# Load order, the place of the softmax divisions, sigmoid by tanh, and one DMA for mask rows, in a fused cross-attention and mixture-of-experts kernel

**Profiler page.** One profiled execution on the slowest core, in us unless ns is written; L12 is line 12 of the kernel. 1 busy time (PEld: TensorE's weight loads), 2 busy tenths in 40 slices (PEclk: granted clock), 3 DMA queues, 4 the chain that ended last, 5 costly groups with the idle time before them and its releaser, 6 DMA issues.

```text
span 100.1 us, 2625 instructions; the slowest of 8 cores (98.3 to 100.1 us)
## 1 busy us (share of the span) xinstructions
PE 80.5 (80%) x1074; PEld 60.9 (61%) x1074; DVE 62.8 (63%) x149; ACT 57.9 (58%) x103; POOL 54.8 (55%) x44
## 2 busy tenths in 40 slices
PE   5911899898209958999999998978997978999950
PEld 5900688776208744655665765666766857788740
DVE  4062537996056348799899789704205867797961
ACT  0501469269026257575888997799970039998000
POOL 7100064788400003999999999999999600445000
PEclk9995569999955599999999999999999999999998
DMA  2979451746899999600001465346000000000000
GB/s 52 290 183 298 150 156 51 202 109 121 149 363 197 197 213 337 209 26 8 0 10 18 192 211 182 100 154 205 7 0 0 7 0 0 0 7 0 0 0 23
DMA packets 5220, 11.07 MB, mean 111 GB/s; under 512 B 593, under 2 KB 2865, under 8 KB 5210
## 3 DMA queue, kind: packets, MB, share of 16 engines
q1 hardware_dynamic: 4506, 10.30, 38.0%
q10 hardware_dynamic: 704, 0.62, 2.8%
HBM read 7.79 MB, written 0.06 MB: 78 GB/s over the span
## 4 chain that ended last, share of the span: by engine, by line
PE 49%; DMA 14%; DVE 14%; ACT 9%; SPq 6%; issue 5%; ACTq 1%; DVEq 0%
PE pv L549 11%; PE ring L496 10%; PE st L529 8%; DMA early<-in_early 8%; DMA mask_raw<-in_mask 7%; SPq L258 6%; PE ring L662 4%; DVE max_part L763 3%; PE st L419 3%; PE st L645 3%; ACT hid L392 2%; PE misc L662 2%; PE pv L662 2%; ACT keys L335 2%; ACT L392 1%
## 5 line engine op out<-in xcount | busy, mean ns | idle before, releaser
L763 DVE TENSOR_REDUCE max_part<-ring 112x1 f32<-112x512 f32 (+1 forms) x48 | 31.1, 675 | 6.1 <-PE ring L496 5.9
L377 ACT ACTIVATE probs<-st 128x896 f32<-128x896 f32 x24 | 21.6, 916 | 5.1 <-PE st L529 4.9
L496 PE MATMUL ring<-keys,qrs 121*112 121x512 f16 (+1 forms) x48 | 19.4, 412 | 5.9 <-DVE max_part L763 5.3
L966 POOL TENSOR_TENSOR w_pair<-w_raw,w_pair 128x1024 f16<-128x1024 f32 x9 | 19.2, 2132 | 0.7
L549 PE MATMUL pv<-probs,v_ext 128*32 128x112 f32 (+1 forms) x384 | 14.2, 265 | 0.5 <-DVE sums L782 0.5
L529 PE MATMUL st<-qrs,keys 121*128 121x112 f16 x192 | 13.5, 213 | 1.0 <-ACT qrs L366 1.0
L529 PEld LDWEIGHTS st<-qrs,keys 121*128 121x128 f16 x192 | 11.3, 100 | 4.2 <-ACT qrs L366 1.4
L496 PEld LDWEIGHTS ring<-keys,qrs 121*112 121x112 f16 x48 | 6.2, 131 | 10.9 <-DVE max_part L763 6.6
L917 POOL TENSOR_TENSOR qrs<-queries,any_key 121x448 f16<-121x448 f16 x3 | 3.3, 1105 | 14.8 <-DVE any_key L712 14.7
L549 PEld LDWEIGHTS pv<-probs,v_ext 128*32 128x32 f32 (+1 forms) x384 | 8.5, 109 | 4.7 <-issue 3.8
L923 POOL COPY keys<-keys 57x3000 f16<-57x3000 f16 x2 | 5.4, 2682 | 10.6 <-DVE keys L735 10.6
(11 more groups left out here) (133 smaller groups left out, 110.4 us busy)
## 6 DMA issues: line engine op xcount, KB each, us to landing
w_raw<-in_w SPq DMA_DIRECT2D x9, 512.0 KB, 4.0
keys<-k_pair SPq DMA_DIRECT2D x4, 375.0 KB, 10.1
keys<-k_pair SPq DMA_DIRECT2D x8, 128.0 KB, 2.4
mask_raw<-in_mask SPq DMA_DIRECT2D x2, 375.0 KB, 7.1
ctx_in<-in_ctx SPq DMA_DIRECT2D x1, 750.0 KB, 9.3
ctx_in<-in_ctx SPq DMA_DIRECT2D x2, 256.0 KB, 3.6
keys<-k_pair SPq DMA_DIRECT2D x4, 119.0 KB, 3.2
late<-in_late SPq DMA_DIRECT2D x1, 287.0 KB, 6.4
```

Source lines behind the costliest of these rows:

```text
L377: nc.scalar.activation(probs[:, u % NPROB, :, :], st[:, u % 2, :, 0:UW], ACT.Exp).then_inc(s["exps_done"], 1)
L496: nc.tensor.matmul(ring[0:QW, g % 2, 0:width(c)], qrs[0:ROWS, b, p, :, :].rearrange("r h q -> r (h q)"), keys[0:ROWS, b, p, chunk(c)], sta ...
L763: nc.vector.tensor_reduce(max_part[:, b * PAIRS + p, c:c + 1], ring[0:QW, g % 2, 0:width(c)], AX.X, ALU.max).then_inc(s["max_read"], 1)
L966: nc.gpsimd.tensor_tensor(w_pair[:, e, :, 1, :], w, w_pair[:, e, :, 0, :], ALU.subtract).then_inc(s["w_split"], 1)
```

**Starting point.**

| what | value |
|---|---|
| median time of 3 runs | 103.4 us (102.79 to 104.12) |
| the profiled execution's own time | 102.69 us |
| span of its slowest core | 100.1 us (cores 98.3 to 100.1) |
| busy, TensorE (PE) | 80.5 us, 80% |
| busy, VectorE (DVE) | 62.8 us, 63% |
| busy, ScalarE (ACT) | 57.9 us, 58% |
| busy, GpSimd (POOL) | 54.8 us, 55% |
| DMA moved | 11.07 MB |

**Reference program.**

```python
# x (16, 56, 128), ctx (16, 1500, 128), mask (16, 56, 1500) all ones; 16 heads of 8
def xattn(query, ctx, mask):
    q, k, v = query @ qw.T + qb, ctx @ kw.T + kb, ctx @ vw.T + vb     # split into heads
    scores = einsum('bhqd,bhkd->bhqk', q * 8 ** -0.5, k)
    probs = softmax(where(mask == 0, -1e9, scores))
    return einsum('bhqk,bhkd->bhqd', probs, v) @ ow.T + ob
def ffn(x):                                                          # 8 experts and a shared one
    scores = sigmoid(x @ gate_w + bias)
    w = the two largest scores, divided by their sum, in their experts' places
    eo = gelu(x @ up_w[e] + up_b[e]) @ down_w[e] + down_b[e]
    out = shared(x) * 0.1 + sum_e w[e] * eo[e] * 0.1
    return out / (max(abs(out)) + 1e-6)
x = x + tanh(g_xattn) * xattn(layernorm(x), ctx, mask)
x = x + tanh(g_ffn) * ffn(layernorm(x))
```

**Modification.**

- The loads: `x`, the second part of `early`, the third chunk of the first context and `w_v` leave ScalarE's queue for SyncE's. The second context's load goes from ahead of the key placements to behind those of chunk 0, the second mask's from behind all twelve to behind those of chunk 1. ScalarE's program starts with the first key store.
- The value projection of chunk 1 moves beside the score chunks, of which four take two pieces in place of one; `count_masked(1, 1)` moves two value stores later.
- Mask rows of the second batch element's pairs 4 to 7 are copied by one DMA in place of two GpSimd copies.
- The divisions move behind the last maximum, with two buffers for `sums`; `fold_bias` moves to unit 21.
- ScalarE scales 5 of the 9 expert weights, after units 1, 4, 7, 9, 12, and VectorE the other 4, after its last maximum.
- Sigmoid is computed as 0.5 tanh(x / 2) + 0.5, and an activation with Gelu is put ahead of it.

```diff
-SCALE_AFTER = (2, 6, 8, 10, 12, 14, 16, 18, 21)
+SCALE_AFTER = (1, 4, 7, 9, 12)
+BESIDE_TWICE = (0, 7, 8, 9)
...
         def _(sp):
+            sp.dma_start(x_tok[:, :], d["x"]).then_inc(s["x_loaded"], 16)
             sp.dma_start(ctx_in[:, 0, 0:CH], d["ctx"][0, :, 0:CH]).then_inc(ctx0_loaded[0], 16)
+            sp.dma_start(early[:, FIRST_COLS:EARLY_COLS],
+                         d["early"][:, FIRST_COLS:EARLY_COLS]).then_inc(s["early_loaded"], 16)
             sp.dma_start(ctx_in[:, 0, chunk(1)], d["ctx"][0, :, chunk(1)]).then_inc(ctx0_loaded[1], 16)
             sp.dma_start(mask_raw[MROW:P, 0, :], d["mask"][0, :, :]).then_inc(mask_loaded[0], 16)
-            sp.dma_start(ctx_in[:, 1, 0:NK], d["ctx"][1, :, :]).then_inc(ctx1_loaded, 16)
+            sp.dma_start(ctx_in[:, 0, chunk(2)], d["ctx"][0, :, chunk(2)]).then_inc(ctx0_loaded[2], 16)
+            sp.dma_start(w_v, d["w_v"]).then_inc(s["wv_loaded"], 16)
...
             for c in range(NCH):
                 for r in (0, 2, 1, 3):
                     place_keys(c, r)
-            sp.dma_start(mask_raw[MROW:P, 1, :], d["mask"][1, :, :]).then_inc(mask_loaded[1], 16)
+                if c == 0:
+                    sp.dma_start(ctx_in[:, 1, 0:NK], d["ctx"][1, :, :]).then_inc(ctx1_loaded, 16)
+                if c == 1:
+                    sp.dma_start(mask_raw[MROW:P, 1, :], d["mask"][1, :, :]).then_inc(mask_loaded[1], 16)
+
             sp.dma_start(late[:, :], d["late"]).then_inc(s["late_loaded"], 16)
             load_weights(0)
...
+            load_weights(1)
+            sp.wait_ge(s["mask1_made"], 1)
+            sp.dma_start(keys[MROW:P, 1, HP:PAIRS, 0:NK],
+                         keys[MROW:P, 1, 0:1, 0:NK].to_broadcast([MPAD, HP, NK])).then_inc(s["mask1_rest"], 16)
             sp.dma_start(pick_down[:, :, :], d["pick_down"]).then_inc(s["picks_loaded"], 16)
-            load_weights(1)
-            load_weights(2)
-            for e in range(3, NE):
+            for e in range(2, NE):
...
+            act.wait_ge(s["warmed"], 1)
+            nc.scalar.activation(warm[:, 1:2], zero[:, :], ACT.Gelu).then_inc(s["warmed"], 1)
...
-            nc.scalar.activation(route[:, :], score[:, :], ACT.Exp, scale=-1.0).then_inc(s["score_exp"], 1)
+            nc.scalar.activation(route[:, :], score[:, :], ACT.Tanh, scale=0.5).then_inc(s["score_tanh"], 1)
...
-                if u in (2 * UNITS, 3 * UNITS):
-                    spread_sums(u // UNITS - 2)
+                if u in (3 * UNITS, 3 * UNITS + 2, 3 * UNITS + 4):
+                    spread_sums((u - 3 * UNITS) // 2)
                 if u == 3 * UNITS + 3:
-                    spread_sums(2)
+                    fold_bias()
...
-                for i in range((2, 2, 2, 3, 3)[u] if u < 5 else 2):
+                for i in range(3 if u < 2 else 2):
...
-                if g == 3 * HALF_CHUNKS + 5:
-                    divide(0)
                 if g in (2 * HALF_CHUNKS + 6, 3 * HALF_CHUNKS + 6):
                     sum_heads(g // HALF_CHUNKS - 2)
+            def scale_weights(e):
+                dve.wait_ge(w_loaded[e % STAGED], 16 * (e // STAGED + 1))
+                w = w_raw[:, e % STAGED, :, :]
+                nc.vector.tensor_scalar(w, w, W_SCALE, None, ALU.mult).then_inc(s["w_scaled_late"], 1)
+
+            scale_weights(len(SCALE_AFTER))
+            divide(0)
+            scale_weights(len(SCALE_AFTER) + 1)
+            sum_heads(2)
             divide(1)
...
             divide(2)
+            for i in range(2, NE - len(SCALE_AFTER)):
+                scale_weights(len(SCALE_AFTER) + i)
             sum_heads(2 * B - 1)
             divide(2 * B - 1)
...
-            for i in range(3):
-                if i == 0:
-                    pool.wait_ge(s["mask1_made"], 1)
-                nc.gpsimd.tensor_copy(keys[MROW:ROWS, 1, 2 * i + 2:2 * i + 4, 0:NK],
+            pool.wait_ge(s["mask1_made"], 1)
+            nc.gpsimd.tensor_copy(keys[MROW:ROWS, 1, 2:HP, 0:NK],
```

More of the change, by code:

```diff
@@ L164, in flamingo_kernel @@
         own_pv = sb("own_pv", [P, S])
-        sums = sb("sums", [P, S])
+        sums = sb("sums", [P, 2, S])
         attn = sb("attn", [P, 2, T])
@@ L195, in flamingo_kernel @@
         warmed ln_step ln_done ln_turned ln_copied q_made q_scaled q_hi_done q_lo_done queries_placed queries_stored
-        mask0_made mask0_spread mask0_rest mask1_made mask_counted
+        mask0_made mask0_spread mask0_rest mask1_made mask1_rest mask_counted
         any_row_done any_spread any_done qrs_a_made qrs_made
@@ L201, in flamingo_kernel @@
         bias_folded bias_added bias_hi_done bias_split
-        w_scaled w_hi_done w_split xn_hi_done xn_split hid_hi_done hid_lo_done hid_lo_by_pool
+        w_scaled w_scaled_late w_hi_done w_split xn_hi_done xn_split hid_hi_done hid_lo_done hid_lo_by_pool
         gates_tanh projected x1_done ffn_step xn_ready xn_turned xn_copied
-        gate_made gate_biased score_exp route_step route_done
+        gate_made gate_biased score_tanh route_step route_done
         up_made gelu_done down_made combined out_step out_ready out_stored
@@ L249, in _, with load_weights @@
         def _(sp):
+            sp.dma_start(x_tok[:, :], d["x"]).then_inc(s["x_loaded"], 16)
             sp.dma_start(ctx_in[:, 0, 0:CH], d["ctx"][0, :, 0:CH]).then_inc(ctx0_loaded[0], 16)
+            sp.dma_start(early[:, FIRST_COLS:EARLY_COLS],
+                         d["early"][:, FIRST_COLS:EARLY_COLS]).then_inc(s["early_loaded"], 16)
             sp.dma_start(ctx_in[:, 0, chunk(1)], d["ctx"][0, :, chunk(1)]).then_inc(ctx0_loaded[1], 16)
             sp.dma_start(mask_raw[MROW:P, 0, :], d["mask"][0, :, :]).then_inc(mask_loaded[0], 16)
-            sp.dma_start(ctx_in[:, 1, 0:NK], d["ctx"][1, :, :]).then_inc(ctx1_loaded, 16)
+            sp.dma_start(ctx_in[:, 0, chunk(2)], d["ctx"][0, :, chunk(2)]).then_inc(ctx0_loaded[2], 16)
+            sp.dma_start(w_v, d["w_v"]).then_inc(s["wv_loaded"], 16)
+            def load_weights(e):
+                sp.dma_start(w_raw[:, e % STAGED, :, :], d["w"][e, :, :, :]).then_inc(w_loaded[e % STAGED], 16)
             def place_keys(c, r):
@@ L263, in _ @@
                     place_keys(c, r)
-            def load_weights(e):
-                sp.dma_start(w_raw[:, e % STAGED, :, :], d["w"][e, :, :, :]).then_inc(w_loaded[e % STAGED], 16)
-            sp.dma_start(mask_raw[MROW:P, 1, :], d["mask"][1, :, :]).then_inc(mask_loaded[1], 16)
+                if c == 0:
+                    sp.dma_start(ctx_in[:, 1, 0:NK], d["ctx"][1, :, :]).then_inc(ctx1_loaded, 16)
+                if c == 1:
+                    sp.dma_start(mask_raw[MROW:P, 1, :], d["mask"][1, :, :]).then_inc(mask_loaded[1], 16)
             sp.dma_start(late[:, :], d["late"]).then_inc(s["late_loaded"], 16)
@@ L290, in _, with store_k0_hi @@
             nc.scalar.dma_start(early[:, 0:FIRST_COLS], d["early"][:, 0:FIRST_COLS]).then_inc(s["first_loaded"], 16)
[L291 to L295, removed]
             act.wait_ge(s["zero_set"], 1)
             nc.scalar.activation(warm[:, 0:1], zero[:, :], ACT.Exp).then_inc(s["warmed"], 1)
+            def store_k0_hi(c):
+                act.wait_ge(s["k_made"], c + 1)
+                nc.scalar.activation(k_pair[:, 0, 0, chunk(c)], k0_bank[c][:, 0:width(c)], ACT.Identity,
+                                     bias=k_bias).then_inc(s["k_hi_made"], 1)
+            act.wait_ge(s["first_loaded"], 16)
+            store_k0_hi(0)
             act.wait_ge(s["early_loaded"], 16)
@@ L304, in _ @@
                 ACT.Copy).then_inc(s["place_made"], 1)
-            def store_k0_hi(c):
-                act.wait_ge(s["k_made"], c + 1)
-                nc.scalar.activation(k_pair[:, 0, 0, chunk(c)], k0_bank[c][:, 0:width(c)], ACT.Identity,
-                                     bias=k_bias).then_inc(s["k_hi_made"], 1)
-            act.wait_ge(s["first_loaded"], 16)
-            store_k0_hi(0)
             act.wait_ge(s["q_scaled"], 1)
@@ L346, in store_queries @@
                                      ring[0:MROW, f, 0:UW], ACT.Copy).then_inc(s["queries_stored"], 1)
+            store_k0_hi(1)
             count_masked(0, HP - 1)
-            store_k0_hi(1)
             store_queries(0)
@@ L356, in _ @@
                 store_k1(c)
+            for c in range(NCH - 1):
+                store_v(1, c)
             count_masked(1, 1)
-            for c in range(NCH):
-                store_v(1, c)
+            store_v(1, NCH - 1)
             nc.scalar.activation(tanh_g[:, :], gates[0:T, :], ACT.Tanh).then_inc(s["gates_tanh"], 1)
@@ L436, in fold_bias @@
                 pe.wait_ge(s["late_loaded"], 16)
+                pe.wait_ge(s["max_read"], B * CHUNKS)
                 for r in range(2):
-                    mm = nc.tensor.matmul(pv[0:1, S:S + D], v_bias[:, r:r + 1], ow_rows[:, r, :],
+                    mm = nc.tensor.matmul(ring[0:1, 0, 0:D], v_bias[:, r:r + 1], ow_rows[:, r, :],
                                           start=(r == 0), stop=(r == 1))
@@ L466, in _ @@
```

(87 more changed lines are left out.)

**Forecast.** Where the change acts, the prediction took the kernel as bound by loads first, one TensorE chain later. Gains of 2 + 3.5 + 1 + 0.6 + 1.2 = 8.3 us, less 1.5, gave 96.6 us, range 93.8 to 100.0.

**After the run.** Run time went down by 6.1%.

| | before | after |
|---|---|---|
| median time | 103.28 us (102.79 to 104.12) | 97.77 us (96.55 to 104.03) |
| ratio after / before | | 0.939, 95% interval 0.920 to 0.958 |
| span of the slowest core | 100.1 us | 94.3 us (cores 91.6 to 94.3) |
| the profiled execution's own time | 102.69 us | 96.55 us |

In some executions the cores of one die run longer at a lower clock; ratios leave such executions out, and as two of the four after are of that kind, the interval is wide. The kernel became 6% faster.

The account below looks back on a forecast made before the run.

Parts of the forecast that it names:

- The first loads, 2 us: Ahead of the query path: second part of `early` lands by about 7.5 us in place of 9.5, 2 us gained.
- The second mask, 3.5 us and 1 us of clock: First pass: mask load issued 3.6 us earlier lands about when needed, 3.5 us, plus some 1 us for TensorE work behind.
- The clock term: Behind the second mask: TensorE work no longer follows an idle stretch at the lower clock, some 1 us gained.
- The copy of the maxima without a scaling in front, 0.6 us: Scaling ending at 66.1 us holds this copy while TensorE's loads idle 0.82 us; without it 0.6 us gained.
- its worst case: Mask stall of 4 us stays, third weight load stalls ScalarE, tanh needs its own 1.28 us table: about 105.5 us.
- The table load, 1.2 us: Ahead of the first Gelu: the 1.28 us load moves to idle time if tanh and Gelu share a table, 1.2 us.
- The 1.5 us taken off: Deducted for VectorE's maxima pacing the first pass, SyncE's loads issued one after another, and mask copy between two weight loads.

**Why the prediction was right, and where it missed.**

The main cause of the measured 6% is the first stage: with its load order and its packing of the value projections alone, put into the kernel before, the kernel took 96.21 us against 103.15, a ratio of 0.935 (0.929 to 0.941), where the whole change measured 0.939 (0.920 to 0.958). In the changed kernel the first score tiles of the second pass start 6.1 us earlier in the mean of the cores (35.7 to 29.7 us), and with the first stage alone 6.3 us. Behind them the change as a whole (divisions, scaling on VectorE, mask copy by DMA, tanh) gives back 1 us. The forecast of 96.6 us, with 93.8 to 100.0, held the measured 97.77, but its sum was made of terms of which some were off. In the mean of the cores it counted 6.5 us ahead of the first tiles, where 6.1 came, and 1.8 us behind them, where 1.0 was lost; the 1.5 us that it took off covered part of that difference.

- **The first loads, 2 us: right.** With them alone in the kernel before it took 101.34 us against 103.45, 2.1 us less. The first matmul on the path to the queries began 2.8 us earlier. The forecast gave this term no part of the clock, but the kernel before ran 10 to 22 us at a mean granted clock of 0.71 behind an idle stretch of TensorE (3.2 to 4.3 us, in front of `early` on six cores and of the first layer norm, which follows `x`, on two), and with the early loads at 0.93. What the landing and what the clock brought was not separated.
- **The second mask, 3.5 us and 1 us of clock: this step failed in size.** It went by the wait of the slowest core (4.3 us); the mean is 2.3 us. And it took a load moved ahead of four others as if they cost nothing. With the mask's load moved alone the kernel gained 1.6 us (101.9 against 103.45), as TensorE then waited 1.7 us in the mean, and up to 3.7 us, for the keys of chunk 2. With the mask put back in the changed kernel the first tiles started no later (29.5 against 29.7 us), though its time was 99.41 us against 97.77, with intervals of the ratios that overlap. The clock term was right in kind: with the mask moved alone the granted clock of 22 to 36 us rose from 0.87 to 0.97.
- **What it did not count: the packing,** that is, value projections put earlier beside the score chunks. In the slowest core before, the last value store ended at 36.3 us, and the copy of the maxima stood behind it on ScalarE and in front of the first tiles. With the last value projections alone moved back to their old place in the changed kernel, the way from the last maximum to the first tiles was 3.56 us in place of 2.13 on every core, the tiles started 0.9 us later and the kernel took 98.63 us.
- **The copy of the maxima without a scaling in front, 0.6 us: the mechanism was right, the gain was not.** No scaling stands there any more, but the stage from the first tiles to the residual sum took 41.2 us in place of 40.8. What the changes behind the tiles were worth together, with nothing in their way, was 0.35 us: five cores of two runs that changed one other thing in the changed kernel, with under 0.8 us of waiting for weights and no fall of the clock, took 40.2 us, where six cores of the kernel before took 40.5. In the changed kernel two things ate it. On cores 0, 1, 4 and 7 ScalarE waited 1.4 to 1.7 us for the third weight load, issued behind the 750 KB mask copy, and the stage took 40.6 to 40.9 us; the forecast had this only as part of its worst case. On cores 2, 3, 5 and 6 the clock fell for 3.4 us soon after the first tiles, and it took 41.6 to 41.7 us. Such a fall stands there on 17 of the 40 cores of the five profiles that have the change behind the tiles, and on none of the 32 of the four that have the old code there; which part of the change brings it is open.
- **The table load, 1.2 us: right, and then lost.** The load moved to idle time and tanh needs none of its own. But the way from the residual sum to the first Gelu grew from 5.65 to 6.02 us, as one layer norm instruction waited 1.4 us for GpSimd to finish splitting the last weights. With that split held until the norm was done, the same way took 4.59 us and the kernel 94.84 us, so the term of 1.2 us measures 1.06 us.
- **The 1.5 us taken off: one of its three reasons failed, and what cost most behind the tiles is in none of them.** VectorE's maxima did not become the pace: in the slowest core VectorE waited 7.1 us for score chunks after, 5.9 before. Loads in one queue did cost (1.5 us of waiting for keys in the mean, none before), and ScalarE's wait for weights grew from 0.5 to 0.85 us in the mean, which fits the mask copy in front of the third load, though that copy was not moved alone. The layer norm's wait for GpSimd and the falls of the clock were not foreseen. The deduction stood beside a mask term too large and a packing term that was missing, so the sum came out near by errors that cancel: that part was luck.

The Trainium skill, on the page SBUF — State Buffer, section "SBUF: two separate sides", says that VectorE and GpSimd share one port pair as an exclusive lock, which a VectorE instruction with two SBUF inputs needs against a GpSimd instruction that reads SBUF, and that the second one blocks for the whole of the first. The traces agree: the delayed instruction has two SBUF inputs and ended at 74.50 us, GpSimd's subtraction at 74.48. In the kernel before, the residual sum, with an input in PSUM, ran inside such a subtraction on seven cores and took 0.35 us, as it does outside of one. The instruction of 0.73 us, which came under the subtraction once that was held back, has one SBUF input, and no run isolates why it waited.

What stays open: the first loads alone bring 1.9 us of the tiles' start, the mask alone 1.8, the packing 0.9, and all of the first stage 6.3. The 1.7 us between are not isolated. With the packing undone in the changed kernel the tiles still start 5.2 us earlier than before (30.6 against 35.7), so most of the 1.7 us lies in the load order and in the value projection of chunk 1, which no run moved alone; the second context's place is not it, as the tiles started at 29.5 us with that put back. Each of the two load changes raised the clock of its own stretch; that the rest is their joint effect on the clock is only argued. Nor do the runs resolve what the mask's place is worth in the changed kernel, as the ratios overlap.

**What to carry to other kernels.**

When loads share a queue that is full, moving one earlier moves others later: price the wait that it creates along with the one that it removes, and read both on all cores, not in the slowest one's row alone. Look also at what stands in program order between the last operand and the first dependent work on the engine that copies it; the last store of another tile there cost 1.4 us here. And before giving work off the critical path to GpSimd or VectorE, look which instructions of the other engine will run beside it: a tiny instruction on the critical path can stand until a large one ends.

**What the runs showed of the hardware.**

- A VectorE instruction on 112 x 1 numbers took 1.64 us on all eight cores and ended within 0.02 us of a GpSimd subtraction of 2.12 us. In the kernel before it took 0.28 to 0.31 us on the six cores where it ended with that subtraction, having started at most 0.3 us ahead of its end, and 0.22 on the other two. Moved out of its way, it took 0.22 us, and another one took 0.73 us in place of 0.17.
- The wait can cost more than itself. On core 0 of the changed kernel TensorE idled 2.03 us in front of the second norm's transposes and the granted clock then fell to its lower level from 75.5 to 78.9 us (0.90 from 66 to 78 us; of the 0.93 from 78 to 94 the larger part lies behind the output); its way from the first Gelu to the output was 15.9 us, against 14.35 on cores at full clock. The other seven cores had the same idle stretch and no fall. Over all profiles, a fall between the residual sum and the output stands on 11 of the 32 cores that had this idle stretch of 2 us, and on none of the 40 that had 0.6 to 0.7 us there. The windows of core 0:

```profile
66.00:78.00 12.00, 9.14 (x132) 7.92 (x124) 8.56 (x31) 4.52 (x14) 6.35 (x4) 0.90 0.01 1
78.00:94.00 16.00, 12.31 (x187) 10.66 (x184) 10.10 (x27) 7.06 (x28) 3.11 (x3) 0.93 0.02 5
```

- Tanh, at 77.05 us, ran behind a table load made for Gelu at 68.19, with no load between, and Gelu again behind it at 77.57.
